# A CIN tower in fp32: gathers issued in other tiles, and the work around the first chunk put in another order

### What does this kernel compute?

```python
e = jnp.stack([tbl_0[ids[:, 0]], ..., tbl_38[ids[:, 38]]], axis=1)      # 512 x 39 x 16
xk = e
for W in (f0, f1, f2):                                                  # each to 128 rows
    z = jnp.einsum('bfd,bgd->bfgd', e, xk).reshape(b, f * g, d)
    xk = jnp.einsum('bpd,pm->bmd', z, W)
    outs.append(xk)
z = jnp.sum(jnp.concatenate(outs, axis=1), axis=-1)
h = jnp.concatenate([z, dense_ctx], axis=1)
h = jnp.maximum(h @ W_top1 + b_top1, 0.0)
h = jnp.maximum(h @ W_top2 + b_top2, 0.0)
y = h @ W_top3
```

### What was edited?

One gather of each chunk is issued in another place: in the tables of GpSimd, tile 3 issues one fewer and tile 0 takes it over, and some stand earlier in their tile. For chunk 0 the squares product is formed and weighed ahead of the six pairs, the release of `x1_high` follows the last pair, and six dummy matmuls stand ahead of the transposes and eight behind them, where eight stood behind. For chunk 1, made beside chunk 0, the fifth and sixth pair tiles and the squares are weighed later, the squares are formed later, and `x1_high`, `x1_low` and the sum over positions stand later in tile 3.

```diff
-GATHERS_AT = [([4], [5, 6]), ([7], [8, 9]), ([], []), ([0], [1, 2, 3])]
-GATHERS_FIRST = [([], range(0, 6)), ([], range(6, GPC)), ([], []), ([0], [1, 2, 3])]
+GATHERS_AT = [([3, 4], [5]), ([6, 7], [8, 9]), ([], []), ([0], [1, 2])]
+GATHERS_FIRST = [([], range(0, 6)), ([], range(6, GPC)), ([], []), ([0], [1, 2])]
...
-BRIDGE, BRIDGE_END = 8, 6
+BRIDGE, BRIDGE_END = [6, 8], 6
...
-WEIGH_FIRST = {(2, 0): 0, (2, 2): 1, (2, 4): 2, (2, 6): 3, (2, 7): 4, (2, 9): 5}
+WEIGH_FIRST = {(2, 0): 0, (2, 2): 1, (2, 4): 2, (2, 6): 3, (2, 8): 4, (3, 0): 5}
 KEEP_SPREAD_FIRST = 1, 2
-SQUARES_FIRST, SQUARES_HIGH_FIRST, SQUARES_LOW_FIRST, WEIGH_SQUARES_FIRST = (2, 3), (2, 3), (2, 8), (2, 9)
+SQUARES_FIRST, SQUARES_HIGH_FIRST, SQUARES_LOW_FIRST, WEIGH_SQUARES_FIRST = (2, 5), (2, 3), (2, 9), (3, 3)
+X1_HIGH_FIRST, X1_LOW_FIRST, SUM_FIRST = (3, 2), (3, 7), (3, 8)
...
@@ ScalarE
-                    if k == TPC - 1 and not last:
+                    if k == TPC - 1 and not last and not first:
                         act.wait_ge(y_done, t * NG)
                         x1_high(c + 1, 0)
...
+                        if first and (k, a) == X1_HIGH_FIRST:
+                            x1_high(c + 1, 0)
...
-                act.wait_ge(squares_used, 1)
+                act.wait_ge(pairs_used, ZT)
                 nc.scalar.copy(x1h[:, TILE:2 * TILE], X1[:, TILE:2 * TILE]).then_inc(x1h_ready, 1)
...
@@ VectorE
-                        if (k, g) == (TPC - 1, 3) and not last:
+                        if (k, g) == (X1_LOW_FIRST if first else (TPC - 1, 3)) and not last:
                             x1_low(c + 1, 0)
-                        if (k, g) == (TPC - 1, 7) and not last:
+                        if (k, g) == (SUM_FIRST if first else (TPC - 1, 7)) and not last:
                             sum_out0(c + 1)
                         if first and (k, g) == REST_AT:
+                            form_squares(0, first=True)
                             for z in range(ZT):
                                 form_pairs(0, z, first=True)
-                            form_squares(0, first=True)
...
@@ TensorE: weigh_pairs starts the sum only where not first, and ends it at the last pair where first;
@@ weigh_first_squares starts it
-                                 start=(z == 0), stop=False).then_inc(pairs_used, 1)
+                                 start=(z == 0 and not first), stop=(first and z == ZT - 1)).then_inc(pairs_used, 1)
...
-                                 start=False, stop=True).then_inc(squares_used, 1)
+                                 start=True, stop=False).then_inc(squares_used, 1)
...
                         if first and (k, g) == TURN_REST_AT:
+                            bank_free(0, 1, 0, False)
+                            warm(Y[0], BRIDGE[0])
                             turn_rest()
-                            bank_free(0, 1, 0, False)
-                            warm(Y[0], BRIDGE)
+                            warm(Y[0], BRIDGE[1])
                         if first and (k, g) == REST_AT:
+                            weigh_first_squares()
                             for z in range(ZT):
                                 weigh_pairs(0, z, first=True)
-                            weigh_first_squares()
                             warm(Y[0], BRIDGE_END)
```

### What did one profiled run look like?

How to read it: one execution, slowest core, us unless ns; L and a number is a source line. 1 busy time by engine, 2 the same in 40 slices (tenths; PEclk the granted TensorE clock), 3 DMA queues, 4 the chain that set the end, 5 groups by cost and what they waited for, 6 DMA issues and landing times.

```text
span 647.4 us, 13181 instructions
## 1 busy us (share of the span) xinstructions
PE 631.8 (98%) x2601; PEld 471.1 (73%) x2601; DVE 545.2 (84%) x1698; ACT 432.5 (67%) x1369; POOL 491.5 (76%) x502
## 2 busy tenths in 40 slices
PE   6889999999999999999999999999999999999998
PEld 6665777777777777777777777776777776777674
DVE  3777999898889899999989898987998898887672
ACT  3644676876767767767677676775676776685661
POOL 6787788989888888888898888868888975567000
PEclk9899999999999999999999999999999999999999
DMA  6441405041221304040504122140505041320000
GB/s 233 115 127 45 146 5 156 2 130 29 87 71 44 114 12 146 12 147 3 155 3 124 35 79 80 34 124 3 156 3 151 8 125 31 137 108 1 1 0 2
DMA packets 34461, 48.26 MB, mean 75 GB/s; under 512 B 8044, under 2 KB 16165, under 8 KB 34188
## 3 DMA queue, kind: packets, MB, share of 16 engines
q1 hardware_dynamic: 29292, 46.75, 22.8%
q0 software_dynamic: 5152, 1.32, 2.4%
HBM read 45.52 MB, written 2.52 MB: 74 GB/s over the span
## 4 chain that ended last, share of the span: by engine, by line
PE 82%; POOL 5%; DMA 4%; issue 3%; SPq 2%; DVE 2%; ACT 1%; DVEq 0%; POOLq 0%; ACTq 0%
PE Y L955 19%; PE Y L957 19%; PE Y L956 19%; PE X L882 11%; PE MISC L916 5%; DMA w<-x_scratch 2%; POOL emb L440 2%; PE Y L1062 1%; PE Y L1060 1%; PE Y L1061 1%; PE Y L1084 1%; POOL emb L434 1%; PE Y L1050 1%; DVE accd L766 1%; POOL sum L469 1%
## 5 line engine op out<-in xcount | busy, mean ns | idle before, releaser
L766 DVE SCALAR_TENSOR_TENSOR accd<-Y,x0t,accd 128x128 f32<-128x128 f32 x1216 | 334.5, 340 | 29.2 <-PE Y L957 27.0
L590 ACT ACTIVATE prod<-Y,x0t 128x128 f32<-128x128 f32 x1024 | 290.4, 376 | 40.3 <-PE Y L957 38.5
L955 PE MATMUL Y<-w1h,x1h 128*128 128x512 f32 (+1 forms) x640 | 289.4, 452 | 0.5 <-DVE accd L766 0.3
L957 PE MATMUL Y<-w1h,x1l 128*128 128x512 f32 (+1 forms) x640 | 247.2, 386 | 0.0
L956 PE MATMUL Y<-w1l,x1h 128*128 128x512 f32 (+1 forms) x640 | 247.1, 386 | 0.0
L434 POOL DMA_INDIRECT emb<-in_tables,rows_now x140 | 135.8, 970 | 35.4 <-issue 24.0
L955 PEld LDWEIGHTS Y<-w1h,x1h 128*128 128x128 f32 x640 | 120.4, 188 | 42.5 <-DVE accd L766 10.7
L956 PEld LDWEIGHTS Y<-w1l,x1h 128*128 128x128 f32 x640 | 120.6, 188 | 40.6 <-issue 15.1
L957 PEld LDWEIGHTS Y<-w1h,x1l 128*128 128x128 f32 x640 | 120.2, 188 | 24.1
L560 ACT COPY G<-MISC 128x320 f32 (+1 forms) x64 | 47.3, 740 | 82.8 <-PE MISC L916 81.9
L469 POOL TENSOR_TENSOR sum<-sum,accd 128x512 f32<-128x512 f32 x64 | 83.3, 1302 | 22.6 <-DVE accd L766 20.7
(11 more groups left out here) (129 smaller groups left out, 391.3 us busy)
## 6 DMA issues: line engine op xcount, KB each, us to landing
w<-x_scratch SPq DMA_DIRECT2D x90, 256.0 KB
w<-x_scratch SPq DMA_DIRECT2D x30, 252.0 KB
w<-x_scratch SPq DMA_DIRECT2D x45, 78.0 KB
w<-in_w SPq DMA_DIRECT2D x1, 2496.0 KB, 8.7
emb<-in_tables,rows_now POOLq DMA_INDIRECT x140
x_scratch<-emb SPq DMA_DIRECT2D x42, 48.8 KB
w<-x_scratch SPq DMA_DIRECT2D x6, 192.0 KB
G<-in_w SPq DMA_DIRECT2D x1, 1024.0 KB, 5.0
```

What stands on the lines that cost most here:

```text
L590: done = nc.scalar.activation(prod[:, par, a, i * M:(i + 1) * M], Y[(k * NG + g) % NY][:, i * M:(i + 1) * M], ACT.Copy, scale=x0t[:, k, f: ...
L766: nc.vector.scalar_tensor_tensor(out=acc, in0=src, scalar=x0t[:, k, f:f + 1], in1=other, op0=ALU.mult, op1=ALU.add).then_inc(acc_step, 1)
L955: nc.tensor.matmul(out_y, x1h[:, here], w1h[:, cols], start=True, stop=False)
L957: nc.tensor.matmul(out_y, x1l[:, here], w1h[:, cols], start=False, stop=True).then_inc(y_done, 1)
```

### How fast was the old version?

| what | value |
|---|---|
| median of 3 runs | 649.34 us (648.24 to 651.46) |
| the profiled execution's own time | 649.21 us |
| its span | 647.4 us |
| TensorE (PE) busy | 631.8 us, 98% of the span |
| VectorE (DVE) busy | 545.2 us, 84% |
| GpSimd (POOL) busy | 491.5 us, 76% |
| ScalarE (ACT) busy | 432.5 us, 67% |
| chain of work that ended last | PE 82%, POOL 5%, DMA 4%, issue 3%, DVE 2%, ACT 1% |

### What was predicted before the run?

The prediction took TensorE to bound the kernel almost everywhere, with the possible gain in the first 65 us. Its terms, 1.5 + 1.57 - 0.8, gave about 2.3 us, so 647.0 us, range 645.0 to 649.0.

### Faster or slower?

Run time went down by 0.67%.

The kernel after the change takes 644.77 us (median of 6 runs, 643.71 to 647.67); the kernel before took 649.49 us beside it (median of 6). The ratio is 0.9933 with a 95% interval of 0.9918 to 0.9948: 4.4 us, or 0.67%, faster.

A forecast was written before the change was run, and what follows sets the result against it.

The forecast's parts named there:

- chunk 0's first layer: End of chunk 0's first layer: squares product placed first runs in VectorE's wait, so tile 1 starts about 1.5 us earlier.
- the gathers: Moved gathers, 64.5 to 600 us: at most about 2 us to win there, counted as nothing.
- the dummies: Dummy matmuls in chunk 0's first layer: they fill a wait for a load and are worth nothing themselves.
- Chunk 1's first layer: End of chunk 1's first layer: TensorE's waits of 1.03 and 0.54 us should go, 1.57 us won.
- the give-back: Tile 3 into tile 0 of chunk 1: later low half of X1 and sum cost 0.3 to 1.2 us of stalls.
- The rival: New 1.5 us wait before chunk 0's fifth pair lowers the clock, late sum costs more: about 650.5 us; slower, chance 0.04.

### Why the prediction came out short

The prediction was 647.0 us, 645.0 to 649.0, most likely within 0.5% of before. The measured median is 644.77 us, just under the range, with a ratio of 0.9933: faster by more than 0.5%, to which it had given a chance of 0.24. It had the direction, and put the largest part of the gain in the wrong place. Its sum was 1.5 us from chunk 0's first layer and 1.57 us from chunk 1's, less 0.8 us given back. In the two traces chunk 0's part measured 0.72 us and chunk 1's, with what it gives back, 0.55 us; the part of the program behind them, in which only the gathers differ, became 3.0 us shorter: 4.3 us together. (Ahead of them the traced execution after the change lost 2.78 us to loads that landed later.)

**The main cause: the gathers, which the prediction counted as nothing.** With the two gather tables alone the kernel took 647.57 us, ratio 0.9964 (0.9946 to 0.9981), 2.3 us faster; the whole change without them is at 0.9987 (0.9971 to 1.0004), so that beside the rest they are worth about 3.5 of the 4.4 us (the intervals leave open whether that is more than the 2.3). The step that failed reads: TensorE is busy 533.24 of 535.50 us from 64.5 to 600 us, "so the gathers have at most about 2 us to win and I count nothing". Two things were wrong in it.

First, about 2 us to win was no reason to count nothing, and idle time of TensorE is not the whole loss. Chunk by chunk, from one chunk's transposes to the next one's, the kernel before lost 2.95 us over 35.1 us each in three chunks behind 415 us (37.16, 35.29 and 35.82 us), where the profile counts 1.83 us of idle TensorE, the longest wait, for GpSimd's result, being 1.02 us. From chunk 2's transposes to the end the change took 1.83 us off that idle time (4.81 to 2.98 us) and 3.0 us off the distance. In the chunk of 37.16 us the rest stands at the same waits: TensorE falls behind the kernel after at three of them and nowhere else (439.71, 447.81 and 448.94 us), by 2.05 us, of which 1.37 us are shown as idle. The matmuls of a group start 0.23 us apart and are shown 0.39 us long; that a wait also costs this overlap fits the difference, but was not tested.

Second, most of it was one event, not a spread of small ones. In all eight traces (before, after, and six kernels with parts of the change) the 135th gather of the execution waits 1.4 us or more, and no other waits as long. In the four kernels with the old tables (the kernel before among them) it waited 4.0 to 4.8 us at the end of tile 3, ahead of tile 0's sums; in the four in which it is asked for behind two of those sums it waited 1.4 to 2.4 us, and the chunk took 35.1 to 35.5 us instead of 37.2 to 37.6. Moving that one gather of each chunk and no other made the kernel 1.8 us faster (0.9972, interval 0.9955 to 0.9989). The gather waits for about the same moment in the chunk either way (431.71 us before, 433.09 after, 16.4 to 16.5 us behind the transposes), so the change does not remove the wait but gives GpSimd work to do in it. In all eight traces that moment is 2.5 to 2.7 us after the last packet of the gathers before it has ended (429.18 us before, 430.41 after). That fits a wait for them to finish, but the loads end at the same time (429.12 and 430.35 us), and no run separates the two or tells why it is this gather. The Trainium skill, "DMA: Bandwidth & Descriptors", section "SWDGE vs HWDGE vs iDMA", states that GpSimd writes the descriptors of its transfers into rings in SBUF that the transfer engines drain; a ring that is full at the 135th would fit, but no run here shows it.

The other 0.9 us of the three chunks are not explained by that gather alone. VectorE waits there for a load of the next chunk's rows (0.13 us at 462 us, 0.65 us at 498 us). A wait for such a load at 461 to 462 us stands in six of the eight traces, with 0.92 and 0.94 us in the two with gathers alone moved, and in neither of the two with the gathers and chunk 0's order; its cause stays open.

**Chunk 0's first layer: right.** The squares product was to leave the end of the layer and save about 1.5 us. With that reordering and the moved dummies alone the kernel took 647.09 us, 0.9972 (0.9959 to 0.9986), 1.8 us faster; from the fifth pair's start to tile 1 it took 3.64 us in that trace against 4.81 before. In the trace after the change it was 4.09, because the last pair then met GpSimd's sum in the place of the squares (1.55 us where it took 0.55 before). That the dummies are worth nothing was not tested alone.

**Chunk 1's first layer: wrong by itself, about right beside the moved gathers.** The waits of 1.03 and 0.54 us were to go, 0.8 us to be given back, 0.8 us to remain. The waits did go: from tile 1 of chunk 0 to chunk 1's transposes it took 23.9 us with the later places alone and 24.2 us with the whole change, against 26.1 before. But alone the later places made the kernel 1.7 us slower (650.34 us, ratio 1.0026, 1.0006 to 1.0045). The mechanism of the give-back was right, its size was not: chunk 2's transposes came 38.03 us behind chunk 1's, where 35.16 is the rule, so 2.9 us were lost, not 0.3 to 1.2. About half, 1.35 us, is the late sum over positions, on which ScalarE and then VectorE wait. The other half the prediction did not have: VectorE's low half of the squares, now later, fell on a sum of GpSimd's, took 2.18 us instead of 0.68, and TensorE waited 1.41 us for it. With the gathers moved too, GpSimd is at a gather at that time, the same instruction takes 0.68 us, and the chunk's stretch is 36.53 us: the give-back is then 1.4 us, still above the estimate. So beside the moved gathers the later places lose nothing: the gathers and chunk 0's order without them took 645.83 us (0.9945, 0.9923 to 0.9967), the whole change 644.77. Whether they win something is not settled.

And the 1.03 us to be saved were of the same kind. Chunk 1's last pair took 1.97 us before because GpSimd's sum ran from 56.68 to 57.97 us; in the kernel with the gathers and chunk 0's order alone it stands in the old place, starts 0.84 us later, takes 0.71 us, and TensorE does not wait for it. With the gathers alone moved it met the sum again (1.95 us, and TensorE waited 1.01 us): whether the two meet hangs on a microsecond.

**The rival, that the new wait ahead of chunk 0's fifth pair lowers the clock: real, but not decisive.** It showed in one of the four traces with chunk 0's new order, that of the kernel with the gathers beside it: behind a wait of 1.66 us the granted clock was 0.50 from 36 to 39 us, which is 1.2 GHz, and the twelve dummies took 2.77 us instead of 1.5. Tile 1 then started 5.15 us after the fifth pair, so chunk 0's gain was gone in that execution. Behind the same wait, 1.51 us long, in the trace of chunk 0's order alone it stayed at 1.00. It did not decide the outcome: the median of the kernel with the gathers and chunk 0's order is still 3.6 us below before. The clock can also fall elsewhere: with the gathers alone it was 0.50 from 60 to 63 us, and from tile 1 to chunk 1's transposes it took 27.7 us where the kernel before, with waits as long there and the clock at 1.00, took 26.1.

### What carries over to other kernels?

An engine that is busy 99.6% of a stretch by the profile can still have 3 us to win in it, and the largest piece can be one event: count the distance between equal events of the loop (one row per iteration) and look at the iterations that are longer than the rest. Where a step that may have to wait, such as the issue of a gather, stands ahead of work that others need, put it behind that work; the wait then costs only what is left of it. And before a step is moved in time, look at what the neighbour engine does at the new time: a VectorE product with both operands in SBUF that falls on a GpSimd sum has to wait until the sum is over. What that costs depends on who waits for the product. TensorE lost 1.41 us to one such meeting. In the kernel before, the last pair of every chunk from 64 to 415 us met a sum too and took 1.61 to 2.31 us, and the chunks took 35.1 to 35.2 us all the same: with the gathers moved, most of these meetings are gone, VectorE is busy 8.45 us less from 75 to 600 us, and those chunks are no faster. One of them, on VectorE and on GpSimd:

```profile
402.65 1.77 DVE L704 TENSOR_TENSOR pairs<-w 126x512 f32<-126x512 f32 x1
```

```profile
402.59 1.27 POOL L455 TENSOR_TENSOR sum<-prod 128x512 f32<-128x512 f32 x1
```

### What did the runs show of the hardware?

VectorE's two-operand instructions with both operands in SBUF and GpSimd's sums exclude each other for a whole instruction. In the eight traces 90 such VectorE instructions of 512 columns took 0.83 to 2.47 us; each met a sum and ended 0.54 to 0.57 us after the sum did. Examples: before, a pair of 1.97 us (56.56 us, sum to 57.97); after, a squares product of 2.47 us (56.55, sum to 58.46); 2.18 us (92.80, sum to 94.42) and 2.17 us (90.70, sum to 92.31) in the kernels with the old gather tables and chunk 1's later places. Ten of 384 columns ended 0.41 to 0.42 us after the sum (before, a squares product at 33.97 us, sum to 35.17). Unhindered they take 0.67 to 0.69 and 0.55 us. It is the second operand in SBUF that counts: the other pairs have theirs, `SPREAD`, in PSUM, and 223 of those that ran beside a sum took 0.67 to 0.69 us. During the issue of a gather the instructions with both operands in SBUF run at full speed (0.68 us from 95.65 us, with a gather from 95.00 to 95.97), if no sum follows close behind. That agrees with the Trainium skill, "SBUF — State Buffer", section "SBUF: two separate sides", by which the two engines share a pair of ports as an exclusive lock held for a whole instruction. The page gives the lock to whichever starts first; by the recorded starts that does not come out here, for 16 of the 90 began 0.01 to 0.61 us ahead of the sum and waited all the same, while 58 that began 0.54 to 0.57 us ahead took 0.67 to 0.68 us.

The long wait of one gather always falls on the 135th of the execution's 161, in all eight traces, whatever the order around it; no other gather waits over 0.74 us.
